# Moving the expert bias step of an eight-expert MoE kernel from ScalarE to VectorE

## The chip, the cores and the metric

The kernel runs on one core of a Trainium2 chip, as one program with one launch. The metric is the device time of one execution in microseconds (us), and the time of a kernel is the median of its runs. Engines are named as the profile names them: PE is TensorE, DVE is VectorE, ACT is ScalarE, POOL is GpSimd, SP is the engine that issues most of the transfers.

## The reference

The input x has 2 x 2048 tokens of 512 channels. It is normalised, and then goes two ways: through a selective state-space layer (convolution, projections, and a recurrence over time with 16 states per channel), and through a mixture of eight experts with two of them chosen for each token and 1024 places for each expert. The output is x plus the product of the two ways. The part that the change touches is the experts' second layer:

```python
h = jax.nn.gelu(jnp.einsum('ecd,edh->ech', disp, fc1_w) + fc1_b[:, None, :], approximate=False)
eo = jnp.einsum('ech,ehd->ecd', h, fc2_w) + fc2_b[:, None, :]
y = jnp.zeros((S, D), x.dtype)
for s in range(K):
    g = (gate_vals[:, s] * valid_l[s].astype(gate_vals.dtype)).astype(x.dtype)
    y = y + g[:, None] * eo[idx[:, s], pos_safe_l[s]]
```

With h of an expert multiplied in four quarters of 512 hidden units, a token's row is gate x fc2_b plus four terms gate x (h quarter x fc2_w quarter).

## The kernel before

There are three stages: `front` (normalisation, routing, projections), `main_loop`, and `tail` (the last elementwise work). `main_loop` takes most of the time. It goes over eight chunks e. Each chunk does one expert (1024 gathered rows, in 8 tiles of 128) and, beside it, one stretch of 512 tokens of the recurrence. A chunk has four quarters (`quarters`: one `first`, two in a loop, one `last`), and a quarter has 16 steps. The order of the work on each engine is written out by hand, and semaphores join the engines.

**PE.** Steps 0 to 7 of a quarter multiply the first layer (`l1`, twelve 512-column matmuls each, since each product is made of three), steps 8 to 15 the second layer (`l2`, into the PSUM tiles `pm`). After each step, `turn_h` (L768) transposes a piece of the recurrence's result from `abuf` (in the trace `a_sb`) into a PSUM tile `pt`. Every fourth `turn_h` waits for a pair of scans: the one after step 4n + 4 waits until `scans(2n + 1)` is done, so the one in step 12 waits for `scans(5)`, the one in step 0 of the next quarter for `scans(7)`, and the one in step 4 of the next quarter for that quarter's `scans(1)`. Before matmuls into a `pm` tile, PE also waits until DVE has read it (`acc_free`, from L1066).

**DVE.** On even steps `scans(i)` (L1078): two scans over `abuf` and `ub`. In steps 8 to 15 `add_part` (L1066): the tile of `part` += gate x `pm`. In every step `sum_up` (L1047 or L1049) reads `pt`. In steps 0 to 7 also `low_h` (L1058), and in the last quarter's steps 8 to 15 `low_x` (L1026).

**POOL.** Eight products `ub = u x brow` per quarter (L988); product i waits until `scans(i - 2)` is done. The low halves of the weights, `w2l` behind the product 2 and `w1l` ahead of product 0 (L977). In the first quarter also the indirect transfers that add the previous expert's eight tiles of `part` to the rows in memory (`add_tile`, L961; semaphores `added0` for tiles 0 to 3 and `added1` for tiles 4 to 7).

**ACT.** The exponentials for the scans (L888), Gelu (L911, L912), the high halves of the weights (`split_w`, L850), and in the first quarter, behind the last Gelu, `bias_part` (L866): it writes gate x fc2_b into the eight tiles of `part`, once the previous contents have been added to memory. ACT's next piece of work behind it is `split_w(it, 0)` of the next quarter. `add_part` of the first quarter waits for `biased`.

**SP.** It loads fc2_b of an expert (`b2`) behind a wait that all eight bias steps of the previous expert are done.

Of the kernel before, what the change touches and what calls it, by code (L numbers as in the profile page):

```python
# [29 lines left out]
ALU = mybir.AluOpType  # L30
ACT = mybir.ActivationFunctionType
AX = mybir.AxisListType.X
ds = bass.ds
# [15 lines left out]
TILES = CAP // P  # L49
# [42 lines left out]
def apart(eng, sem):  # L92

    eng.sem_inc(sem, 1)
# [518 lines left out]
def main_loop(nc, a, dr, keep):  # L613

    with ExitStack() as ctx:
# [7 lines left out]
        part = sb("part", [P, TILES, D])  # L623
        b2 = sb("b2_sb", [P, D])
# [12 lines left out]
        s_ = sems("m_", """ident raw_in w_hi w_lo x_got0 x_got1 x_got2 x_got3 x_turned x_hi x_lo l1 gelu h_free l2  # L637
            acc_free exp h_turned summed bmul scan b_in0 b_in1 d_in u_in0 u_in1 s_out0 s_out1 s_out2 s_out3
            b2_in staged add_staged added0 added1 cleared biased carried act_at dve_at pool_at sp_at""")
# [21 lines left out]
        def quarters(e, eng, quarter):  # L661


            quarter(e * NQ, 0, True, False)
            with eng.Fori(1, NQ - 1) as q:
                quarter(e * NQ + q, q, False, False)
            quarter(e * NQ + NQ - 1, NQ - 1, False, True)
# [167 lines left out]
        def _(act):  # L835
# [20 lines left out]
            def chunk(e):  # L856
                begins = isinstance(e, int)

                def bias_part(t):

                    if t % 4 == 0:
                        act.wait_ge(s_[f"added{t // 4}"], 64 * e + 64)
                        act.wait_ge(s_["b2_in"], 16 * e + 16)
                        apart(act, s_["act_at"])
                    gate = keep["gate"][:].rearrange("p e j -> p (e j)")[:, ds(TILES * e + t, 1)]
                    act.activation(part[:, t, :], b2[:], ACT.Copy, scale=gate).then_inc(s_["biased"], 1)  # L866

                def quarter(it, q, first, last):
                    def exp(i):

# [35 lines left out]
                    for g in range(2):  # L906
# [8 lines left out]
                        if g == 0:  # L915
                            for i in range(LATE, 8):
                                exp(i)
                    if first:
                        for t in range(TILES):
                            bias_part(t)  # L920

                quarters(e, act, quarter)


            for t in range(TILES):
                split_x(0, t, pm[:, t % 4, :])
                if t == 3:
                    split_w(0, 0)
            chunk(0)
            with act.Fori(1, NCH) as e:  # L930
                chunk(e)
# [83 lines left out]
        def _(dve):  # L1015
# [8 lines left out]
            def low_x(e, t, bank):  # L1024
                dve.wait_ge(s_["x_hi"], TILES * e + t + 1)
                dve.tensor_tensor(xTl[:, :, t * P:(t + 1) * P], bank.rearrange("p (k s) -> p k s", k=KT),  # L1026
                                  xTh[:, :, t * P:(t + 1) * P].bitcast(F32), ALU.subtract).then_inc(s_["x_lo"], 1)
# [26 lines left out]
            def chunk(e):  # L1054
                def low_h(it, s):
                    g, j = s // 4, s % 4
                    dve.wait_ge(s_["gelu"], 8 * it + s + 1)
                    dve.tensor_tensor(hl[:, g, j, :], pm[:, j, :], hh[:, g, j, :].bitcast(F32), ALU.subtract).then_inc(s_["h_free"], 1)  # L1058

                def add_part(it, t, first):  # L1060

                    gate = keep["gate"][:].rearrange("p e j -> p (e j)")[:, ds(8 * e + t, 1)]
                    if first:
                        dve.wait_ge(s_["biased"], TILES * e + t + 2)
                    dve.wait_ge(s_["l2"], 8 * it + t + 2)
                    dve.scalar_tensor_tensor(out=part[:, t, :], in0=pm[:, t % 4, :], scalar=gate, in1=part[:, t, :],  # L1066
                                             op0=ALU.mult, op1=ALU.add).then_inc(s_["acc_free"], 1)

                def quarter(it, q, first, last):

                    def scans(i):
                        m, h = i // 2, i % 2

                        dve.wait_ge(s_["exp"], 8 * it + i + 2)
                        dve.wait_ge(s_["bmul"], 8 * it + i + 5)
                        for k in range(2):
                            col = (q * NPQ + m) * KT + 2 * h + k
                            op = dve.tensor_tensor_scan(abuf[:, m, 2 * h + k, :], abuf[:, m, 2 * h + k, :], ub[:, h, k, :],  # L1078
                                                        state[:, ds(col, 1)], ALU.mult, ALU.add)
                        op.then_inc(s_["scan"], 1)  # L1080

                    for s in range(STEPS):
                        if s % 2 == 0:
                            scans(s // 2)
                        if s >= 8:
                            add_part(it, s - 8, first)
                        if not (first and isinstance(e, int) and s < LAG):
                            sum_up(e, q, s, first, last)
                        if s < 8:
                            low_h(it, s)  # L1090
                        elif last:
                            low_x(e + 1, s - 8, pt[:, (1 + 2 * (s - 8)) % 4, :])

                quarters(e, dve, quarter)
# [194 lines left out]
```

## Time and profile before

| What | Value |
|---|---|
| Time, median of 3 runs | 2164.58 us (2164.23, 2164.58, 2175.82) |
| Profiled execution | 2175.82 us, with a span of 2174.0 us from the first to the last instruction |
| Mean granted TensorE clock | 0.936 of full speed |
| PE busy | 1884.3 us, 87% |
| DVE busy | 1909.0 us, 88% |
| ACT busy | 1215.3 us, 56% |
| POOL busy | 1383.0 us, 64% |

Busy shares are averages over all stages. An instruction that stands still inside an engine, because something that it needs is held, counts as busy. In the rows, "idle before" and the name behind an arrow tell for how long the engine had nothing to run and what ended that.

### The profile page before, as it was taken

The numbers are of one execution on the slowest core, as the hardware profiler recorded it, in microseconds if no ns is written. First come the engines' busy times: TensorE is split into PE (matmuls) and PEld (weight loads), VectorE is DVE, ScalarE is ACT, GpSimd is POOL, SyncE is SP. The second block draws the span as 40 slices with busy tenths as digits, with TensorE's granted clock in tenths as the row PEclk, the third lists the DMA queues.
The fourth block names the chain that finished last, engine by engine and source line by source line (L and its number), as shares of the span: only waits on it lengthen the run. The fifth ranks groups of instructions, "written<-read, shape, count | busy, mean of one in ns | idle before, by whom it ended". The sixth has DMA issues, their size and how long they took to land. (4 is left out here: it accounts for less than half of the span.)

```text
span 2174.0 us, 30995 instructions
## 1 busy us (share of the span) xinstructions
PE 1884.3 (87%) x9160; PEld 1477.4 (68%) x9160; DVE 1909.0 (88%) x2038; ACT 1215.3 (56%) x1778; POOL 1383.0 (64%) x606
## 2 busy tenths in 40 slices
PE   6667829999999999999999999999999999999500
PEld 3223317888778788878887888788877887788400
DVE  6777938988998889898989998999899989988599
ACT  3265737656656665656565655665656565655121
POOL 1167748657866676667567756675667566766444
PEclk9877758999999999999999999999999999999855
DMA  9623344214421451235124412441244124321597
GB/s 290 238 44 77 118 187 97 83 58 140 96 80 63 136 117 63 68 128 116 63 68 133 116 58 68 147 102 58 73 142 102 58 79 152 89 75 62 133 320 248
DMA packets 89192, 246.96 MB, mean 114 GB/s; under 512 B 13296, under 2 KB 14320, under 8 KB 77808
## 3 DMA queue, kind: packets, MB, share of 16 engines
q1 hardware_dynamic: 70640, 207.30, 28.2%
q0 software_dynamic: 18176, 37.83, 9.6%
q8 instruction: 72, 1.18, 0.2%
q14 instruction: 48, 0.39, 0.1%
q10 hardware_dynamic: 256, 0.26, 0.1%
HBM read 173.66 MB, written 71.70 MB: 113 GB/s over the span
## 5 line engine op out<-in xcount | busy, mean ns | idle before, releaser
L988 POOL TENSOR_TENSOR ub_sb<-u_sb,brow_sb 128x1024 f32<-128x1024 f32 x256 | 639.7, 2499 | 410.2 <-DVE a_sb L1078 406.3
L1078 DVE TENSOR_TENSOR_SCAN a_sb<-a_sb,state,ub_sb 128x512 f32<-128x512 f32 x512 | 884.5, 1767 | 11.6 <-issue 7.7
L738 PE MATMUL pm<-xTh,w1l 128*128 128x512 f32 x1024 | 424.2, 414 | 11.8 <-DVE xTl L1026 5.3
L738 PE MATMUL pm<-w2h,hl 128*128 128x512 f32 x1024 | 423.9, 414 | 0.0
L740 PE MATMUL pm<-xTh,w1h 128*128 128x512 f32 x1024 | 402.8, 393 | 0.0
L740 PE MATMUL pm<-w2h,hh 128*128 128x512 f32 x1024 | 402.5, 393 | 0.0
L739 PE MATMUL pm<-w2l,hh 128*128 128x512 f32 x1024 | 399.5, 390 | 0.0
L739 PE MATMUL pm<-xTl,w1h 128*128 128x512 f32 x1024 | 399.3, 390 | 0.0
L1049 DVE SCALAR_TENSOR_TENSOR s_acc<-pt,ct_keep,s_acc 128x512 f32<-128x512 f32 x480 | 352.1, 734 | 27.1 <-PE pt L768 26.2
L888 ACT ACTIVATE a_sb<-delta_sb,neg_a_keep 128x512 f32<-128x512 f32 x512 | 330.1, 713 | 6.5
L768 PE MATMUL pt<-m_ident,a_sb 128*128 128x128 f32 x2048 | 308.2, 273 | 25.5 <-DVE a_sb L1078 17.8
L768 PEld LDWEIGHTS pt<-m_ident,a_sb 128*128 128x128 f32 x2048 | 250.6, 139 | 100.4 <-issue 24.0
L911 ACT ACTIVATE hh<-pm,b_keep 128x512 fp32r<-128x512 f32 x256 | 176.1, 688 | 176.3 <-PE pm L740 172.1
L1058 DVE TENSOR_TENSOR hl<-pm,hh 128x512 fp32r<-128x512 f32 x256 | 174.4, 681 | 73.4 <-ACT pm L912 69.4
L738 PEld LDWEIGHTS pm<-xTh,w1l 128*128 128x128 f32 x1024 | 193.6, 189 | 44.4 <-issue 8.3
L740 PEld LDWEIGHTS pm<-xTh,w1h 128*128 128x128 f32 x1024 | 192.8, 188 | 44.0
L740 PEld LDWEIGHTS pm<-w2h,hh 128*128 128x128 f32 x1024 | 192.6, 188 | 43.5
L739 PEld LDWEIGHTS pm<-xTl,w1h 128*128 128x128 f32 x1024 | 194.1, 190 | 32.8
L739 PEld LDWEIGHTS pm<-w2l,hh 128*128 128x128 f32 x1024 | 194.0, 189 | 32.8
L738 PEld LDWEIGHTS pm<-w2h,hl 128*128 128x128 f32 x1024 | 193.4, 189 | 30.8
L977 POOL TENSOR_TENSOR w2l<-w_raw,w2h 128x2048 fp32r<-128x2048 f32 x32 | 176.9, 5527 | 55.2 <-ACT w2h L850 55.2
L1066 DVE SCALAR_TENSOR_TENSOR part<-pm,gate_keep,part 128x512 f32<-128x512 f32 x256 | 186.8, 730 | 27.8 <-PE pm L740 27.8
(130 smaller groups left out, 2139.9 us busy)
## 6 DMA issues: line engine op xcount, KB each, us to landing
w_raw<-in_w SPq DMA_DIRECT2D x64, 1024.0 KB, 5.0
brow_sb<-b_chunks SPq DMA_DIRECT2D x128, 256.0 KB, 3.5
moe_rows<-zeros_sb SPq DMA_DIRECT2D x5, 2048.0 KB, 16.8
xin_sb<-in_x SPq DMA_DIRECT2D x8, 1024.0 KB, 6.3
xn_rows<-xn_sb SPq DMA_DIRECT2D x8, 1024.0 KB, 8.5
delta_chunks<-ln_sb SPq DMA_DIRECT2D x8, 1024.0 KB
u_chunks<-u_now_sb SPq DMA_DIRECT2D x16, 512.0 KB, 4.7
delta_sb<-delta_chunks SPq DMA_DIRECT2D x8, 1024.0 KB, 7.8
```

Of the source, the lines that this page charges most:

```text
L738: pe.matmul(out, sl, mh, start=start, stop=False)
L739: pe.matmul(out, sh, ml, start=False, stop=False)
L740: return pe.matmul(out, sh, mh, start=False, stop=stop)
L768: mm = pe.transpose(pt[:, bank(s, last), kt * P:(kt + 1) * P], abuf[:, m, kt, tb * P:(tb + 1) * P], ident[:])
L888: op = act.activation(abuf[:, m, kt, :], delta[:, kt, :], ACT.Exp, scale=keep["neg_a"][:].rearrange("p n k -> p (n k)")[:, ds(col, 1)])
L911: act.activation(hh[:, g, j, :], pm[:, j, :], ACT.Gelu, bias=bias)
L977: pool.tensor_tensor(lo[:].rearrange("p k f -> p (k f)"), raw[:], hi[:].rearrange("p k f -> p (k f)").bitcast(F32), ALU.subtract).then_inc ...
L988: pool.tensor_tensor(ub[:, h], u[:, 2 * h:2 * h + 2, :], brow[:, m % 2:m % 2 + 1, :].to_broadcast([P, 2, CH]), ALU.mult).then_inc(s_["bmul ...
L1049: dve.scalar_tensor_tensor(out=acc, in0=h, scalar=c, in1=acc, op0=ALU.mult, op1=ALU.add).then_inc(s_["summed"], 1)
L1058: dve.tensor_tensor(hl[:, g, j, :], pm[:, j, :], hh[:, g, j, :].bitcast(F32), ALU.subtract).then_inc(s_["h_free"], 1)
L1066: dve.scalar_tensor_tensor(out=part[:, t, :], in0=pm[:, t % 4, :], scalar=gate, in1=part[:, t, :], op0=ALU.mult, op1=ALU.add).then_inc(s_[ ...
L1078: op = dve.tensor_tensor_scan(abuf[:, m, 2 * h + k, :], abuf[:, m, 2 * h + k, :], ub[:, h, k, :], state[:, ds(col, 1)], ALU.mult, ALU.add)
```

## The change

`bias_part` leaves ACT, with its waits and its semaphore increment. In its place `add_part` of the first quarter issues a `tensor_scalar` on DVE, which multiplies `b2` by the gate column and writes the same tile of `part`, directly ahead of the instruction that adds to that tile. The two waits (`added`, `b2_in`) stand ahead of it for tiles 0 and 4. The wait for `biased` stays, and is now a wait of DVE for its own instruction just issued.

```diff
@@ -856,15 +856,6 @@
-                def bias_part(t):
-
-                    if t % 4 == 0:
-                        act.wait_ge(s_[f"added{t // 4}"], 64 * e + 64)
-                        act.wait_ge(s_["b2_in"], 16 * e + 16)
-                        apart(act, s_["act_at"])
-                    gate = keep["gate"][:].rearrange("p e j -> p (e j)")[:, ds(TILES * e + t, 1)]
-                    act.activation(part[:, t, :], b2[:], ACT.Copy, scale=gate).then_inc(s_["biased"], 1)
-
@@ -915,9 +906,6 @@
-                    if first:
-                        for t in range(TILES):
-                            bias_part(t)
 
                 quarters(e, act, quarter)
 
@@ -1061,6 +1049,11 @@
 
                     gate = keep["gate"][:].rearrange("p e j -> p (e j)")[:, ds(8 * e + t, 1)]
                     if first:
+
+                        if t % 4 == 0:
+                            dve.wait_ge(s_[f"added{t // 4}"], 64 * e + 64)
+                            dve.wait_ge(s_["b2_in"], 16 * e + 16)
+                        dve.tensor_scalar(part[:, t, :], b2[:], gate, None, ALU.mult).then_inc(s_["biased"], 1)
                         dve.wait_ge(s_["biased"], TILES * e + t + 2)
                     dve.wait_ge(s_["l2"], 8 * it + t + 2)
```

## Rows read from the trace of the kernel before

**Rows 1.** Stretches of the span: busy us of each engine, PE's clock, DMA.

```profile
600.00:800.00 200.00, 195.45 (x992) 161.23 (x990) 181.31 (x190) 117.65 (x172) 135.46 (x55) 1.00 0.33 97
```

**Rows 2.** Timeline of PE, main loop: instructions before which it sat idle.

```profile
402.55 0.65 PE L768 MATMUL pt<-m_ident,a_sb 128*128 128x128 f32 x4 [0.37 <-DVE a_sb L1078]
...
601.97 0.65 PE L768 MATMUL pt<-m_ident,a_sb 128*128 128x128 f32 x4 [0.36 <-DVE a_sb L1078]
616.07 0.65 PE L768 MATMUL pt<-m_ident,a_sb 128*128 128x128 f32 x4 [1.12 <-DVE a_sb L1078]
...
1883.66 0.65 PE L768 MATMUL pt<-m_ident,a_sb 128*128 128x128 f32 x4 [0.39 <-DVE a_sb L1078]
1897.76 0.65 PE L768 MATMUL pt<-m_ident,a_sb 128*128 128x128 f32 x4 [1.10 <-DVE a_sb L1078]
```

**Rows 3.** Timeline of DVE, chunk 1, first quarter from step 8 and beyond.

```profile
582.43 0.72 DVE L1066 SCALAR_TENSOR_TENSOR part<-pm,gate_keep,part 128x512 f32<-128x512 f32 x1
583.07 0.74 DVE L1049 SCALAR_TENSOR_TENSOR s_acc<-pt,ct_keep,s_acc 128x512 f32<-128x512 f32 x1
...
585.05 2.44 DVE L1078 TENSOR_TENSOR_SCAN a_sb<-a_sb,state,ub_sb 128x512 f32<-128x512 f32 x2
587.41 0.72 DVE L1066 SCALAR_TENSOR_TENSOR part<-pm,gate_keep,part 128x512 f32<-128x512 f32 x1
...
590.03 6.76 DVE L1078 TENSOR_TENSOR_SCAN a_sb<-a_sb,state,ub_sb 128x512 f32<-128x512 f32 x2
...
599.33 2.44 DVE L1078 TENSOR_TENSOR_SCAN a_sb<-a_sb,state,ub_sb 128x512 f32<-128x512 f32 x2
...
632.26 0.75 DVE L1066 SCALAR_TENSOR_TENSOR part<-pm,gate_keep,part 128x512 f32<-128x512 f32 x1 [0.43 <-PE pm L740]
```

**Rows 4.** Timeline of POOL, the same stretch.

```profile
582.60 2.57 POOL L988 TENSOR_TENSOR ub_sb<-u_sb,brow_sb 128x1024 f32<-128x1024 f32 x1
587.57 2.42 POOL L988 TENSOR_TENSOR ub_sb<-u_sb,brow_sb 128x1024 f32<-128x1024 f32 x1 [2.41 <-DVE a_sb L1078]
590.89 4.80 POOL L977 TENSOR_TENSOR w1l<-w_raw,w1h 128x2048 fp32r<-128x2048 f32 x1 [0.90 <-ACT w1h L850]
```

**Rows 5.** Timeline of ACT, the same stretch.

```profile
574.01 2.55 ACT L866 ACTIVATE part<-b_sb,gate_keep 128x512 f32<-128x512 f32 x4
586.45 2.56 ACT L866 ACTIVATE part<-b_sb,gate_keep 128x512 f32<-128x512 f32 x4 [9.88 <-DMA moe_rows<-part,add_now]
588.91 1.90 ACT L850 ACTIVATE w1h<-w_raw 128x2048 fp32r<-128x2048 f32 x1
```

**Rows 6.** One line each: TENSOR_SCALAR instructions, ns min/median/max.

```profile
L1184 DVE TENSOR_SCALAR t_o<-t_x,mean_keep,rstd_keep x32: 536/540/547, 2063.0 to 2160.6; 128x512 f32<-128x512 f32 x32
L580 DVE TENSOR_SCALAR back_sb<-za_sb x16: 673/683/2254, 120.6 to 289.1; 128x1024 f32<-128x1024 f32 x16
L1047 DVE TENSOR_SCALAR s_acc<-pt,ct_keep x32: 717/726/743, 351.2 to 1858.6; 128x512 f32<-128x512 f32 x32
```

**Rows 7.** Timeline of the front stage, DVE and POOL.

```profile
99.82 1.92 DVE L502 TENSOR_SCALAR conv_sb<-xnT_sb,chan_sb 128x512 f32<-128x512 f32 x4
...
120.60 1.28 DVE L580 TENSOR_SCALAR back_sb<-za_sb 128x1024 f32<-128x1024 f32 x2
121.91 1.22 DVE L584 TENSOR_TENSOR back_sb<-za_sb,back_sb 128x1024 f32<-128x1024 f32 x1
...
215.59 5.34 POOL L445 TENSOR_TENSOR u_now_sb<-ln_sb,xnT_sb 128x1024 f32<-128x1024 f32 x2 [4.88 <-DVE ln_sb L592]
216.50 5.81 DVE L502 TENSOR_SCALAR conv_sb<-xnT_sb,chan_sb 128x512 f32 x4
```

**Rows 8.** Timeline of the tail: DVE and POOL started close together.

```profile
2088.55 1.22 DVE L1189 TENSOR_TENSOR t_o<-t_o,t_s 128x1024 f32<-128x1024 f32 x1
2088.71 3.25 POOL L1169 TENSOR_TENSOR t_o<-t_o,t_D 128x1024 f32<-128x1024 f32 x1 [3.33 <-DVE t_o L1184]
```

**Rows 9.** Stretches of chunk 0: busy us of PE, its granted clock, DMA.

```profile
356.00:359.00 3.00, 1.71 (x8) 1.00 0.53 108
...
360.00:366.00 6.00, 4.90 (x14) 0.50 1.02 230
```

## The prediction

> **What bounds the kernel now.** I first read the stretches of the main loop. PE is busy 195.45 of 200 us at full clock, and DVE 181.31 of 200 [rows 1]: PE sets the pace on the average, and DVE is so near to it that the question is where in a chunk DVE is the later of the two. For that I read PE's timeline for every instruction before which PE sat idle. Two such waits come back in each chunk, both of `turn_h` for a scan [rows 2]: one in step 0 of the second quarter (waits for `scans(7)` of the first quarter, 0.36 us at 601.97) and one in step 4 of it (waits for `scans(1)`, 1.12 us at 616.07). The second is there in all eight chunks, from 402.55 to 1897.76, the first in seven. A wait that is not zero means no slack: at that place PE starts when DVE is done. Third, DVE's own timeline: from the first quarter's step 8 to 632.26, where it first waits for PE again [rows 3], DVE has no idle time. So between these two points the chain that sets the end runs over DVE, and the added instructions stand in the middle of it. The waits that ACT has in the bias step (9.88 us [rows 5]) are on an engine with much room.
>
> **What is removed.** Eight activations of ACT per chunk, 2.55 + 2.56 us, and the wait of 9.88 us for the added rows [rows 5]. No row of DVE or PE waits for them. One thing follows from them: the high half of the next weights came at 588.91, behind the bias steps, and POOL waited 0.90 us for it before it made the low half [rows 4]. Without the bias steps that half is ready some 15 us earlier, and POOL goes on directly. Worth: nothing by itself, as PE never waits for the low half.
>
> **What is moved and costs nothing.** The waits of tiles 0 and 4 for `added` and `b2_in`: ACT passed the first by 574.01 and the second by 586.45, while DVE comes to tile 0 at 582.43 and to tile 4 after 596.7 (590.03 + 6.76) [rows 3, 5]. They are 8 and 10 us early. Without that cover DVE would stand until then, and PE with it. SP's load of `b2` waits for the eighth bias step of the chunk before, now up to a quarter later than before, still more than 100 us early in a chunk of 213.6. What is queued behind the waits on DVE is all its work; nothing in it is late by them.
>
> **What is added.** Eight `tensor_scalar` per chunk on DVE, 128x512, SBUF to SBUF, one scalar column. The trace has no such form with one column. Nearest: the same shape with two scalar columns, 540 ns [rows 6]. Below: half of the 128x1024 form without a column, 0.34 us. Above: the form that reads PSUM, 0.73 us. I take 0.54, as shape, memory and scalar kind are those of the nearest row. Independent ones follow each other every 0.48 us (four in 1.92 [rows 7]), but here the next instruction waits for this one's result, so the overlap is lost and a gap of about 0.03 us is added (120.60 + 1.28 to 121.91 [rows 7]). I take 0.58 us per tile, 8 x 0.58 = 4.6 us per chunk if nothing else happens.
>
> The Trainium skill ("VectorE: DVE Perf Modes", section on the TRN2 errata) gives 58 + columns / mode factor cycles at 0.96 GHz, which for 512 columns in the two-port mode is an estimate of 0.33 us. The row of this shape has 536 ns as its least [rows 6], and I go by the row; by the page the sum below would be some 0.21 x 8 = 1.7 us per chunk less.
>
> **The clash with POOL.** This is the larger part. Four `tensor_scalar` that take 1.92 us alone took 5.81 us while POOL ran a product [rows 7], so this form stands still while POOL computes from SBUF. So do the scans: a pair takes 2.44 us, and 6.76 us where POOL's L977 runs beside it [rows 3, 4]. The instructions that lie between the scans now, L1066 and L1049, read PSUM and keep 0.72 to 0.74 us while POOL's product runs. The present order fits exactly: a pair of scans, then four PSUM instructions in 2.62 us (587.41 to 590.03), under which POOL's product of 2.42 us runs, because it is released by the pair's end (587.57). A period is 4.98 us (585.05 to 590.03).
>
> After the change, counted from the start of a pair: bias tile 1 starts at 2.36, ahead of POOL, as the instruction behind the pair starts 0.16 us before the product (587.41 against 587.57); where the two start like that in the tail, POOL waits and DVE does not (3.25 us for POOL, 1.22 for DVE [rows 8]). POOL then runs from 2.9 to about 5.25. DVE: 2.36 + 0.58, two PSUM instructions of 0.65 to 4.25, and bias tile 2 stands still until 5.2; then 0.54, its two PSUM instructions, and the next pair starts at 7.06. Instead of 4.98: +2.1 us, of which 1.2 is work and 0.9 is standing still.
>
> There are four such pairs of steps. In the second, POOL's L977 (4.7 us) follows its product at once. Before, it held up the second scan of `scans(6)` (6.76 - 2.44 = 4.3 us); after, it holds bias tile 3: 2.9 + 2.35 + 4.7 = 9.95, next pair at 11.8. This and the following pair together: 11.8 + 7.06 = 18.9 us against 14.28 (585.05 to 599.33), +4.6. Sum: 2.1 + 4.6 + 2.1 = 8.8 us, I take 8.7 per chunk. `scans(7)` of the first quarter comes 6.7 us late and `scans(1)` of the next 8.7. The slack there is none, so PE is late by as much. DVE catches up after that as now, because PE is late too.
>
> The Trainium skill ("SBUF — State Buffer", section "SBUF: two separate sides") describes this as an exclusive lock on a port pair that VectorE and GpSimd share: who starts first has it for the whole instruction. The rows agree (5.81 against 1.92 us). A further page ("Perfetto Trace Analysis", "Optimizing Scalar/DVE Operations") advises to offload from a saturated DVE to Scalar, which is the opposite of this change.
>
> **Sum.** 8 chunks x 8.7 = 70 us. The profiled execution took 2175.82 us (span 2174.0 and 1.8 around it) and would take 2246. It is 11 us above the other two runs and the median 2164.58; against the median the sum is 2234.
>
> **Rivals.**
> - *No standing still for POOL.* Only the work counts, 4.6 us x 8 = 37 us: 2202; with 0.48 per tile 31 us, 2196. For it: POOL's waits may shift the products out of the way. Against: each product is released by the pair of scans just ahead.
> - *The clock falls.* PE's stops grow to 2 to 7 us. In chunk 0 a stop of 3.39 us at 361.10 was followed by a clock of 0.50 over about 6 us [rows 9], some 3 us of work lost. If it falls behind step 4 of the second quarter, where PE has no later wait, it adds 3 us per chunk: 8 x 3.2 = 26 us, 2260. Against: if it falls at step 0, the wait at step 4 swallows it.
> - *POOL takes its product ahead of bias tile 1.* Then tile 1 stands for 2.4 us and a period becomes 8.6 us, the two around L977 22 us: 14.8 us per chunk, 118 us, 2283. Against: the order of 587.41 and 587.57.
> - *Hidden.* DVE's extra work falls into slack, 2165. Against: PE's waits for DVE in all eight chunks.
> - *Faster.* With the high half early, POOL's L977 starts right at its product's end (590.0) level with `scans(6)`; if the scans go first, L977 lies under the 2.6 us of PSUM instructions and only 2.0 of its 4.3 us are left. That gains 2.3 us x 8 = 18 us, 2146. It decides only if a bias tile costs DVE less than 2.3 / 8 = 0.29 us.
>
> **How the numbers follow.** Forecast 0.60, no standing still 0.14, clock 0.13, POOL first 0.05, hidden 0.05, faster 0.03. The likeliest gives 2234. The range 2196 to 2262 takes in the first three, 0.87. A change of 0.5% (11 us) is about what a measurement of this kernel can tell from none. Slower by more than that 0.92, within it 0.05, faster 0.03.
>
> **What the profile after would show.** `tensor_scalar` x64 in `add_part`, every second one about 0.54 us, every second longer (1.4 us, one per chunk some 6 us), and the scans of the first quarter's second half at 2.4 us, the 6.76 gone. DVE busy up by about 70 us. PE's wait for `scans(7)` grown from 0.36 to several us, with new waits ahead of it, together with that of step 4 8 to 9 us more per chunk; chunks of 222 us instead of 213.6 (1883.66 less 601.97, over six [rows 2]). ACT's idle time larger, and nobody waiting for it. Wrong if all the new instructions take about 0.54 us (then 2202), or if PE's waits in the second quarter stay as they are.

## The result, and the profile after

The median after is 2215.31 us (six runs, 2211.73 to 2223.63), against 2165.11 us before (six runs, 2163.17 to 2175.82): 50.2 us more. The ratio over all executions on record is 1.0228, with a 95% interval of 1.0204 to 1.0253. The forecast of 2234 was 70 us slower; the range of 2196 to 2262 holds the result.

The first rows of the page of the kernel after (busy us of each engine, share of the span, instructions):

```profile
span 2220.3 us, 30939 instructions
...
PE 1890.7 (85%) x9160; PEld 1483.9 (67%) x9160; DVE 1955.3 (88%) x2102; ACT 1177.1 (53%) x1714; POOL 1383.9 (62%) x606
```

DVE's busy time grew by 46.3 us, which is what the span grew by (2220.3 less 2174.0). The engines' shares hardly moved; a share says nothing of such a change. The new instructions, in one line of the kernel after (ns min/median/max, first and last start):

```profile
L1056 DVE TENSOR_SCALAR part<-b_sb,gate_keep x64: 452/836/1193, 366.8 to 1929.2; 128x512 f32<-128x512 f32 x64
```

The least and the most are far apart for one shape. The durations fall in two groups of 32, one at 0.45 to 0.53 us and one at 1.15 to 1.19, and the median of 836 ns lies between them: no instruction took it. DVE's timeline after, in the same stretch as [rows 3] (L1071 is the scans, L1059 the instruction that adds, L1037 `sum_up`):

```profile
586.80 0.50 DVE L1056 TENSOR_SCALAR part<-b_sb,gate_keep 128x512 f32<-128x512 f32 x1
...
591.20 2.45 DVE L1071 TENSOR_TENSOR_SCAN a_sb<-a_sb,state,ub_sb 128x512 f32<-128x512 f32 x2
593.57 0.47 DVE L1056 TENSOR_SCALAR part<-b_sb,gate_keep 128x512 f32<-128x512 f32 x1
594.07 0.75 DVE L1059 SCALAR_TENSOR_TENSOR part<-pm,gate_keep,part 128x512 f32<-128x512 f32 x1
594.74 0.74 DVE L1037 SCALAR_TENSOR_TENSOR s_acc<-pt,ct_keep,s_acc 128x512 f32<-128x512 f32 x1
595.40 1.18 DVE L1056 TENSOR_SCALAR part<-b_sb,gate_keep 128x512 f32<-128x512 f32 x1
...
597.94 5.36 DVE L1071 TENSOR_TENSOR_SCAN a_sb<-a_sb,state,ub_sb 128x512 f32<-128x512 f32 x2
603.23 0.45 DVE L1056 TENSOR_SCALAR part<-b_sb,gate_keep 128x512 f32<-128x512 f32 x1
...
607.57 2.45 DVE L1071 TENSOR_TENSOR_SCAN a_sb<-a_sb,state,ub_sb 128x512 f32<-128x512 f32 x2
...
614.28 2.45 DVE L1071 TENSOR_TENSOR_SCAN a_sb<-a_sb,state,ub_sb 128x512 f32<-128x512 f32 x2
```

and POOL's in the same stretch (L976 the product, L965 the low half `w1l`), beside [rows 4]:

```profile
593.73 2.56 POOL L976 TENSOR_TENSOR ub_sb<-u_sb,brow_sb 128x1024 f32<-128x1024 f32 x1 [4.18 <-DVE a_sb L1071]
596.26 4.79 POOL L965 TENSOR_TENSOR w1l<-w_raw,w1h 128x2048 fp32r<-128x2048 f32 x1
603.38 2.55 POOL L976 TENSOR_TENSOR ub_sb<-u_sb,brow_sb 128x1024 f32<-128x1024 f32 x1 [2.33 <-DVE a_sb L1071]
```

Read the two together. The bias tile at 593.57 starts ahead of the product and takes 0.47 us. The one at 595.40 meets the product, which ends at 596.29, and takes 1.18 us. It is then served *ahead* of L965, which is issued at 596.26: it does not stand for it. The 4.79 us of L965 fall on the scans at 597.94 instead, which take 5.36 us, less than the 6.76 us of [rows 3], since part of L965 now lies under PSUM instructions.

The last pair of [rows 3] ends where the next quarter's first scans start, in the kernel before at:

```profile
604.31 2.44 DVE L1078 TENSOR_TENSOR_SCAN a_sb<-a_sb,state,ub_sb 128x512 f32<-128x512 f32 x2
```

From the starts of the scans, the pairs of steps are:

| From one pair of scans to the next | before | after | difference | predicted |
|---|---|---|---|---|
| from the end of `scans(4)` to `scans(5)` | 2.62 (582.43 to 585.05) | 4.40 (586.80 to 591.20) | +1.78 | +2.1 |
| `scans(5)` to `(6)` | 4.98 | 6.74 | +1.76 | +4.6 with the next |
| `scans(6)` to `(7)`, with the low half | 9.30 | 9.63 | +0.33 | |
| `scans(7)` to the next quarter's `(0)` | 4.98 | 6.71 | +1.73 | +2.1 |
| Sum per chunk | | | +5.60 | +8.8 |

PE's timeline after, where it sat idle in two of the chunks, beside [rows 2]:

```profile
604.52 0.50 PE L738 MATMUL pm<-xTh,w1l 128*128 128x512 f32 x1 [0.50 <-DVE part L1059]
610.22 0.76 PE L768 MATMUL pt<-m_ident,a_sb 128*128 128x128 f32 x4 [2.68 <-DVE a_sb L1071]
...
626.03 0.65 PE L768 MATMUL pt<-m_ident,a_sb 128*128 128x128 f32 x4 [1.24 <-DVE a_sb L1071]
...
1485.39 0.65 PE L768 MATMUL pt<-m_ident,a_sb 128*128 128x128 f32 x4 [2.67 <-DVE a_sb L1071]
...
1501.21 0.86 PE L768 MATMUL pt<-m_ident,a_sb 128*128 128x128 f32 x4 [2.85 <-DVE a_sb L1071]
```

The wait in step 0 grew from 0.36 to 2.68 us. The wait in step 4 looks unchanged in the first of these chunks (1.24 us) and is 2.85 us in the other. The difference is the clock. Stretches of the kernel after (PE's, PEld's, DVE's, ACT's and POOL's busy us, PE's granted clock, DMA):

```profile
611.00:613.00 2.00, 2.00 (x6) 1.52 (x6) 1.96 (x4) 0.00 (x0) 1.63 (x1) 0.50 0.04 8
1486.00:1488.00 2.00, 2.00 (x11) 1.62 (x10) 2.00 (x3) 0.00 (x0) 1.84 (x1) 1.00 0.04 8
...
1502.00:1506.00 4.00, 4.00 (x13) 3.10 (x12) 4.00 (x6) 1.41 (x3) 1.53 (x1) 0.64 0.29 71
...
1648.00:1652.00 4.00, 4.00 (x14) 3.04 (x13) 2.78 (x5) 2.09 (x3) 2.64 (x3) 0.57 0.22 19
```

A clock of 0.50 is the lower level, 1.2 GHz. Where it fell behind the stop in step 0, PE lost the time before step 4 and waited less there, so nothing was added. Where it fell behind step 4, as at 1502, no wait follows that could swallow it.

A chunk from one step 0 to the next takes 218.6 to 218.9 us (the first 218.83, 610.22 to 829.05), a regular one before 213.1 to 213.4: +5.6, as the table has it, or 45 us for eight. Two chunks are longer, 222.04 and 220.20 us (1485.39 to 1707.43 to 1927.63). In both the clock fell behind step 4, to 0.64 over 1502 to 1506 and 0.65 over 1724 to 1728, and each time PE's way from step 4 to its next wait is 1.6 us longer (139.42 us from 1501.21 on, against 137.79 from 626.03 on). In the first of them it fell a second time, behind a wait of 1.80 us at 1647.33 (0.57 over 1648 to 1652), which is the other 1.6 of its 3.2 us. In chunk 0 it fell behind step 4 too (0.59 over 406 to 410). The kernel before has one such fall, behind a wait of 1.86 us at 973.97, in a chunk of 214.89 us. Four falls less one, at 1.6 us each, are 5 us.

So 45 us are DVE's stretch and about 5 are the clock. The sum is not exact: the two profiled executions differ by 46.3 us and the medians by 50.2. Of that difference 2.1 us lie ahead of the change, as PE waits for the first scans of chunk 0 at 361.10 before and at 358.96 after.

### The profile page after: what moved, and what is told of

The parts are those of the page before. It is cut to its first block and busy times, and to the rows that moved or that the text cites. A ratio compares the mean times of both kernels' runs of the same rounds, so it can differ in the third digit from the quotient of the medians.

```text
span 2220.3 us, 30939 instructions
## 1 busy us (share of the span) xinstructions
PE 1890.7 (85%) x9160; PEld 1483.9 (67%) x9160; DVE 1955.3 (88%) x2102; ACT 1177.1 (53%) x1714; POOL 1383.9 (62%) x606
## 3 DMA queue, kind: packets, MB, share of 16 engines
q8 instruction: 72, 1.18, 0.2%
## 5 line engine op out<-in xcount | busy, mean ns | idle before, releaser
L976 POOL TENSOR_TENSOR ub_sb<-u_sb,brow_sb 128x1024 f32<-128x1024 f32 x256 | 642.6, 2510 | 463.0 <-DVE a_sb L1071 460.2
L1071 DVE TENSOR_TENSOR_SCAN a_sb<-a_sb,state,ub_sb 128x512 f32<-128x512 f32 x512 | 876.6, 1752 | 12.1 <-issue 7.8
L738 PE MATMUL pm<-xTh,w1l 128*128 128x512 f32 x1024 | 429.4, 419 | 14.9 <-DVE part L1059 6.5
L1037 DVE SCALAR_TENSOR_TENSOR s_acc<-pt,ct_keep,s_acc 128x512 f32<-128x512 f32 x480 | 353.1, 736 | 28.3 <-PE pt L768 27.4
L768 PE MATMUL pt<-m_ident,a_sb 128*128 128x128 f32 x2048 | 311.2, 275 | 54.0 <-DVE a_sb L1071 46.3
L738 PEld LDWEIGHTS pm<-xTh,w1l 128*128 128x128 f32 x1024 | 196.4, 192 | 50.2 <-DVE part L1059 8.6
L872 ACT ACTIVATE state<-a_sb,going_keep 128x4 f32 (+1 forms) x96 | 28.6, 298 | 362.3 <-PE pt L768 362.3
L1059 DVE SCALAR_TENSOR_TENSOR part<-pm,gate_keep,part 128x512 f32<-128x512 f32 x256 | 188.5, 736 | 30.7 <-PE pm L740 28.3
```

What stands on the lines that cost most here:

```text
L738: pe.matmul(out, sl, mh, start=start, stop=False)
L768: mm = pe.transpose(pt[:, bank(s, last), kt * P:(kt + 1) * P], abuf[:, m, kt, tb * P:(tb + 1) * P], ident[:])
L976: pool.tensor_tensor(ub[:, h], u[:, 2 * h:2 * h + 2, :], brow[:, m % 2:m % 2 + 1, :].to_broadcast([P, 2, CH]), ALU.mult).then_inc(s_["bmul ...
L1037: dve.scalar_tensor_tensor(out=acc, in0=h, scalar=c, in1=acc, op0=ALU.mult, op1=ALU.add).then_inc(s_["summed"], 1)
```

## The experiments

Each ratio compares the kernel with the kernel before, run beside it, with its 95% interval. The edits show the lines that matter, and "..." stands for lines left out.

| Run (executions) | Median, us | Before, us | Ratio |
|---|---|---|---|
| no_bias (11) | 2173.09 | 2164.59 | 1.0038 [1.0025, 1.0051] |
| both (4) | 2215.50 | 2164.59 | 1.0233 [1.0199, 1.0268] |
| psum (4) | 2196.16 | 2164.59 | 1.0145 [1.0116, 1.0174] |
| pairs (4) | 2255.41 | 2164.59 | 1.0412 [1.0377, 1.0446] |
| ahead (4) | 2189.02 | 2164.95 | 1.0113 [1.0097, 1.0130] |
| tiles_0_3 (4) | 2182.25 | 2164.95 | 1.0084 [1.0067, 1.0101] |
| tiles_4_7 (4) | 2201.64 | 2164.95 | 1.0168 [1.0151, 1.0185] |
| middle (5) | 2218.07 | 2164.95 | 1.0243 [1.0226, 1.0261] |
| early_high (12) | 2170.46 | 2167.58 | 1.0010 [0.9973, 1.0048] |
| act_start (12) | 2167.41 | 2167.58 | 1.0000 [0.9968, 1.0032] |
| half_add (7) | 2157.32 | 2163.27 | 0.9974 [0.9963, 0.9986] |

### ACT's side alone (no_bias), and the change without it (both)

`no_bias` takes the bias steps from ACT and puts none on DVE; the first quarter writes `part` with one multiplication.

```diff
-                    act.activation(part[:, t, :], b2[:], ACT.Copy, scale=gate).then_inc(s_["biased"], 1)
...
+                        dve.tensor_scalar(part[:, t, :], pm[:, t % 4, :], gate, None, ALU.mult).then_inc(s_["acc_free"], 1)
+                        return
...
```

> The bias is left out: ScalarE has no bias step, VectorE has none either (its first instruction on a tile of part writes gate x pm). Only ScalarE's side of the change is left, the high half of the next weights being ready early. Theory 1 (the cost is all in VectorE's eight instructions, ScalarE's side is worth nothing): 2165 us like the kernel before, within 0.5%. Rival (the early high half lets POOL's L977 slip under the PSUM instructions, 2.3 us per chunk): 2147 us. Rival (the changed order on ScalarE costs part of the loss): 2175 or more.

`both` is the kernel after, with eight activations left on ACT behind the same waits. They write a tile that nobody reads.

```diff
-                    act.activation(part[:, t, :], b2[:], ACT.Copy, scale=gate).then_inc(s_["biased"], 1)
+                    act.wait_ge(s_["idled"], TILES * e + t + 1)
+                    act.activation(idle[:, t % 2, :].rearrange("p (j k) -> p j k", k=P), ident[:].unsqueeze(1).to_broadcast([P, 4, P]), ACT.Copy, scale=gate).then_inc(s_["idled"], 1)
...
+                        dve.tensor_scalar(part[:, t, :], b2[:], gate, None, ALU.mult).then_inc(s_["biased"], 1)
```

> As after the change on VectorE, but ScalarE keeps eight activations of the same size with the same waits, which write to a tile that nobody reads. Theory 1: 2215 us as after the change, perhaps 1 us per chunk more, as POOL's L977 comes 0.9 us later again. Rival (a saving of 1 to 2 us per chunk after the change came from the early high half): 2225 to 2235 us.

Measured: `no_bias` is 8.5 us slower than before, though it does less. `both` is as slow as the kernel after (2215.50 against 2215.31), and its rows are the same: L981, its `w1l`, runs 4.80 us from 585.19 and the scans take 5.37 us from 586.87, where after has 4.79 and 5.36. The high half is made behind the eight activations again (ACT ends it at 583.78), but DVE's stretch is longer now, so it is ready ahead of L981 and POOL does not wait for it. So no part of the 50 us is seen to come from ACT's side, in either direction. Alone it does cost something. DVE's timeline in `no_bias`, the pair around the low half:

```profile
582.76 2.46 DVE L1072 TENSOR_TENSOR_SCAN a_sb<-a_sb,state,ub_sb 128x512 f32<-128x512 f32 x2 [1.95 <-POOL ub_sb L976]
...
587.90 9.13 DVE L1072 TENSOR_TENSOR_SCAN a_sb<-a_sb,state,ub_sb 128x512 f32<-128x512 f32 x2
```

and POOL's:

```profile
584.88 5.33 POOL L976 TENSOR_TENSOR ub_sb<-u_sb,brow_sb 128x1024 f32<-128x1024 f32 x2
589.72 5.04 POOL L965 TENSOR_TENSOR w1l<-w_raw,w1h 128x2048 fp32r<-128x2048 f32 x1
```

POOL came later to its products here, behind its transfers for `add_tile`, so DVE waited for a product, and the scans at 587.90 met a product and the low half in a row. Why POOL is later in the chunk without ACT's bias steps was not followed up, and the kernel also differs in its first instruction on `part`, so which of the two makes the 8.5 us is not shown.

### The work without the clash (psum)

The kernel before, with eight instructions added on DVE at the same places. They read 352 columns of PSUM, so that each costs about what a bias tile costs, but does not stand still for POOL.

```diff
+                    if first:
+                        dve.wait_ge(s_["idled"], TILES * e + t + 1)
+                        dve.tensor_scalar(idle[:, t % 2, 0:IDLE], pm[:, t % 4, 0:IDLE], gate, None, ALU.mult).then_inc(s_["idled"], 1)
```

> The kernel before, with eight more instructions per chunk on VectorE at the same places, 352 columns read from PSUM (about 0.48 us start to start each), whose result nobody reads. They lengthen VectorE's chain as the bias instructions do, but need not stand still for POOL. Theory 1 (work plus standing still for POOL's product): each pair of steps 1.0 us longer in place of 1.76, 3.8 us per chunk, 2196 us; the instructions keep their 0.5 us throughout. Rival (only the number and length of instructions counts, the standing still is made good elsewhere): 2210 to 2215 us.

Measured: 2196.16, which is 31.6 us more. DVE's timeline in `psum`:

```profile
578.72 2.44 DVE L1083 TENSOR_TENSOR_SCAN a_sb<-a_sb,state,ub_sb 128x512 f32<-128x512 f32 x2
581.09 0.55 DVE L1070 TENSOR_SCALAR idle<-pm,gate_keep 128x352 f32<-128x352 f32 x1
581.56 0.73 DVE L1071 SCALAR_TENSOR_TENSOR part<-pm,gate_keep,part 128x512 f32<-128x512 f32 x1
...
582.88 0.57 DVE L1070 TENSOR_SCALAR idle<-pm,gate_keep 128x352 f32<-128x352 f32 x1
...
584.69 5.99 DVE L1083 TENSOR_TENSOR_SCAN a_sb<-a_sb,state,ub_sb 128x512 f32<-128x512 f32 x2
...
600.16 2.44 DVE L1083 TENSOR_TENSOR_SCAN a_sb<-a_sb,state,ub_sb 128x512 f32<-128x512 f32 x2
```

and a stretch of it, as above:

```profile
815.00:819.00 4.00, 4.00 (x13) 3.23 (x12) 4.00 (x6) 0.39 (x1) 1.92 (x1) 0.57 0.13 38
```

Each costs 0.47 to 0.49 us from start to start (581.09 to 581.56, 582.88 to 583.37), and 64 of them are 31 us. That this is so near to the 31.6 measured is chance. An ordinary pair is 5.97 us (578.72 to 584.69), one full us more than before. But the low half's hold is shorter, 5.99 here in place of 6.76 and 5.80 in later chunks, so a chunk grows by 3.2 us here and by 3.0 in the later ones: 24 to 25 us for eight. Chunks in which the clock stays at 1.00 take 216.0 to 216.2 us against 213.2, which agrees; four others take 217.8 to 219.7 us, with the clock at 0.57 to 0.64 behind a wait, as at 815. So DVE's work in this stretch is paid at about four fifths of its length, and the rest of the 31.6 us is there with a clock that falls more often.

### Where in the pair the bias tiles stand (pairs, ahead)

`pairs` is the kernel after with both bias tiles of a pair directly behind the scans.

```diff
+                        if t % 2 == 0:
+                            gates = keep["gate"][:].rearrange("p e j -> p (e j)")
+                            for v in (t, t + 1):
+                                dve.tensor_scalar(part[:, v, :], b2[:], gates[:, ds(8 * e + v, 1)], None, ALU.mult).then_inc(s_["biased"], 1)
```

> As after the change, but the bias instructions of tiles t and t + 1 stand together directly behind the pair of scans, ahead of POOL's next product. Theory 1: neither stands still, POOL's product starts 0.9 us late and lies under the PSUM instructions; each pair of steps about 1.0 us longer than before the change in place of 1.76, so 2190 to 2197 us. Rival (only work counts, or the wait of VectorE for its own instruction): 2210 to 2215 us.

Measured: 2255.41, 40 us more than after. This expectation failed, and the reason is in two timelines of `pairs`. DVE's:

```profile
587.58 2.44 DVE L1074 TENSOR_TENSOR_SCAN a_sb<-a_sb,state,ub_sb 128x512 f32<-128x512 f32 x2
589.95 2.99 DVE L1059 TENSOR_SCALAR part<-b_sb,gate_keep 128x512 f32<-128x512 f32 x2
```

and POOL's:

```profile
590.10 2.55 POOL L976 TENSOR_TENSOR ub_sb<-u_sb,brow_sb 128x1024 f32<-128x1024 f32 x1 [5.37 <-DVE a_sb L1074]
```

Two bias tiles take 2.99 us where two alone take about 0.92. POOL is released 0.15 us after the first has started. It does not wait for both: it gets its turn between them, and the second stands until the product ends at 592.65 and is done at 592.94. The period is 7.91 us (587.58 to 595.49) against 6.74 after, where two PSUM instructions lie between the tiles and cover most of the product. DVE and POOL take turns from one instruction to the next. The four pairs of a chunk account for 28 of the 40 us; the rest is there with the clock, which was at 0.50 from 624 to 630, where PE came out of a stop of 3.98 us in step 4, and fell there in every chunk.

`ahead` puts one tile of a pair ahead of the scans and the other directly behind them, so that neither should meet the product.

```diff
+                def bias(e, t):
...
+                    dve.tensor_scalar(part[:, t, :], b2[:], gate, None, ALU.mult).then_inc(s_["biased"], 1)
...
+                        if t % 2 == 0:
+                            bias(e, t)
...
+                        if first and s >= 8 and s % 2 == 0:
...
+                            bias(e, s - 7)
                         if s % 2 == 0:
                             scans(s // 2)
```

> As after the change, but the bias instruction of each odd tile is issued ahead of the pair of scans (POOL's product is over by then), that of each even tile behind the pair (ahead of POOL's next product), so the same eight instructions, none of them while POOL computes. Theory 1 (work plus standing still where POOL and VectorE take turns on a port): none stands still, each 0.46 us, a pair of steps about 1.0 us longer than before the change in place of 1.74; 2190 to 2198 us, as with the eight PSUM instructions. Rival (the place among the instructions does not matter): 2215 us.

Measured: 2189.02, 26 us better than after and 24 worse than before. The new instructions in `ahead`, in one line:

```profile
L1050 DVE TENSOR_SCALAR part<-b_sb,gate_keep x64: 452/469/4450, 352.7 to 1895.3; 128x512 f32<-128x512 f32 x64
```

DVE's timeline in `ahead`, with the first bias tile of the chunk, and from the low half to the pair behind it:

```profile
570.77 2.39 DVE L1050 TENSOR_SCALAR part<-b_sb,gate_keep 128x512 f32<-128x512 f32 x1
...
584.49 4.42 DVE L1050 TENSOR_SCALAR part<-b_sb,gate_keep 128x512 f32<-128x512 f32 x1
588.83 2.45 DVE L1073 TENSOR_TENSOR_SCAN a_sb<-a_sb,state,ub_sb 128x512 f32<-128x512 f32 x2
591.21 0.46 DVE L1050 TENSOR_SCALAR part<-b_sb,gate_keep 128x512 f32<-128x512 f32 x1
...
594.34 0.48 DVE L1050 TENSOR_SCALAR part<-b_sb,gate_keep 128x512 f32<-128x512 f32 x1
594.73 2.45 DVE L1073 TENSOR_TENSOR_SCAN a_sb<-a_sb,state,ub_sb 128x512 f32<-128x512 f32 x2
```

Six of the eight tiles of a chunk take 0.46 to 0.48 us. The other two stand: the first for a product (2.37 to 2.40 us, and 3.57 in the first chunk) and one for the low half (4.42 us here). The scans behind each of the two then do not: `scans(4)` takes 2.45 us in place of 4.35 (at 578.15 in the kernel before), and `scans(6)` 2.45 in place of 6.76. Each hold is paid once, whoever pays. An ordinary period is 5.90 us (588.83 to 594.73), 0.92 over that of before, which is the bare work of two tiles. A regular chunk takes 216.4 us, 3.2 more than before, so about 26 us for eight are bare work. Against the kernel after, the order alone gives back 26 us, of which the chunks' rows show 2.4 us each, 19 in all; the rest is there with a clock that falls less often, three times from chunk 0's second quarter on in place of nine.

### Half of the tiles at a time (tiles_0_3, tiles_4_7)

Tiles 0 to 3 on DVE and 4 to 7 left on ACT, and the reverse (then `t >= 4`, and `range(4)`):

```diff
-                        for t in range(TILES):
+                        for t in range(4, TILES):
                             bias_part(t)
...
+                        if t < 4:
...
+                            dve.tensor_scalar(part[:, t, :], b2[:], gate, None, ALU.mult).then_inc(s_["biased"], 1)
```

> Tiles 0 to 3 get their bias on VectorE, tiles 4 to 7 on ScalarE as before the change. Theory 1: two pairs of steps 1.76 us longer, and since VectorE is late by then, POOL's L977 holds up the scans 1.4 us less: 2.1 us per chunk, 2182 us. Rival (half of the instructions, half of the loss): 2190 us.

> Tiles 4 to 7 get their bias on VectorE, tiles 0 to 3 on ScalarE. Theory 1: POOL's L977 comes with no delay against scans that are not late, which costs about 1 us per chunk as in the kernel without a bias, and two pairs of steps get 1.74 us longer: 4.5 us per chunk, 2200 us. Rival (half of the loss): 2190 us.

Measured: 17.3 us and 36.7 us more than before, together 54.0 against the 50.2 of the change. Both halves have four tiles per chunk, and yet one costs twice the other, so the price is of the place, not of the tile. DVE's timeline in `tiles_4_7`:

```profile
585.82 6.76 DVE L1087 TENSOR_TENSOR_SCAN a_sb<-a_sb,state,ub_sb 128x512 f32<-128x512 f32 x2
592.51 0.46 DVE L1070 TENSOR_SCALAR part<-b_sb,gate_keep 128x512 f32<-128x512 f32 x1
...
594.33 1.18 DVE L1070 TENSOR_SCALAR part<-b_sb,gate_keep 128x512 f32<-128x512 f32 x1
```

With no bias tiles ahead of it the low half holds the scans for the full 6.76 us, as before, and all four tiles come on top. In `tiles_0_3` part of their price is given back by the shorter hold (5.38 us), as in the kernel after.

That explains only part of the factor of two. The table compares the stretch from the end of `scans(4)` to the next quarter's `scans(0)` in chunk 1, which before is 21.88 us, with the measured times. The last column has how often the clock fell in the profiled execution, from chunk 0's second quarter to the end of the main loop, where the kernel before has one fall:

| Run | Stretch grows by, us | Times eight | Measured | Clock falls |
|---|---|---|---|---|
| tiles_0_3 | 2.2 | 17 | 17 | 2 |
| psum | 3.2 | 25 | 32 | 9 |
| tiles_4_7 | 3.5 | 28 | 37 | 12 |
| after | 5.6 | 45 | 50 | 9 |
| pairs | 9.1 | 73 | 91 | 14 |

Where the clock hardly falls (`tiles_0_3`), the stretch alone gives the time. Where it falls often, the time is longer by 5 to 18 us, though some falls lie ahead of a wait that swallows them. That the clock makes the whole of this remainder is argued from these rows, not shown by a run of its own.

### At another place (middle)

The first quarter multiplies only. The bias is added in the later steps of the second and third quarter, where, by the prediction's last sentence on the sum, DVE "catches up".

```diff
+                        rows = part[:].rearrange("p t d -> p (t d)")[:, ds(tile * D, D)]
+                        dve.scalar_tensor_tensor(out=rows, in0=b2[:], scalar=gates[:, ds(8 * e + tile, 1)], in1=rows,
+                                                 op0=ALU.mult, op1=ALU.add).then_inc(s_["biased"], 1)
```

> The bias is taken out of the first quarter (its first instruction on a tile writes gate x pm) and added by VectorE in steps 12 to 15 of the second and third quarters, eight two-input instructions per chunk of about 0.7 us that can stand still for POOL too. Theory 1 (the place in the chunk decides: behind step 8 of the second quarter VectorE has caught up with TensorE and waits for it): the extra work is hidden, 2165 to 2180 us, the upper part being the 8 us that the early high half costs. Rival (VectorE at 88% is so near the bound that work anywhere costs its time): 8 x (0.7 to 1.4) x 8 = 45 to 90 us more, 2210 to 2255 us.

Measured: 2218.07, no better than after. This failed too. The instructions in `middle`, in one line:

```profile
L1065 DVE SCALAR_TENSOR_TENSOR part<-b_sb,gate_keep,part x64: 719/1088/1459, 429.9 to 2036.0; 128x512 f32 x64
```

PE's timeline in `middle`, where it sat idle in chunk 1's second half:

```profile
671.48 0.65 PE L768 MATMUL pt<-m_ident,a_sb 128*128 128x128 f32 x4 [1.89 <-DVE a_sb L1081]
...
726.19 0.65 PE L768 MATMUL pt<-m_ident,a_sb 128*128 128x128 f32 x4 [1.91 <-DVE a_sb L1081]
```

The form with two SBUF tiles costs 0.72 us where it starts ahead of a product and 1.45 where it meets one, half of them each (the median of 1088 ns lies between), so four are 4.4 us per quarter. PE waits in step 4 of the third and fourth quarter, where before it had not, and the two waits are 3.8 us per chunk, 30 us for eight. The slack there, which the first idle time of DVE at 632.26 [rows 3] seemed to promise, is smaller than 4.4 us per quarter. The rest of the 53 us is not split: the first quarter here is that of `no_bias`, which costs 8.5 us by itself, and the clock fell behind both of the waits shown (0.57 over 672 to 676, 0.60 over 727 to 731). The profiled execution is the slowest of the five (2228.61; the fastest took 2205.30).

### Versions that might beat before (early_high, act_start, half_add)

`early_high`: the kernel before, with the high half for the second quarter made between bias tiles 3 and 4 (the rival "faster" by itself).

```diff
-                    if not (first and begins):
+                    if not (first and begins) and not second:
                         split_w(it, 0)
...
-                        for t in range(TILES):
+                        for t in range(4):
                             bias_part(t)
...
+                        split_w(it + 1, 0)
+                        for t in range(4, TILES):
+                            bias_part(t)
```

> The kernel before, with the high half of the second quarter's first-layer weights made between the bias of tile 3 and that of tile 4, some 12 us earlier, all else kept on its engine (ScalarE's loop over quarters is written out). Theory 1 as the kernel without a bias left it (the early high half lets POOL's L977 start right at the product's end, ahead of the scan that is waiting): 2170 to 2175 us. Rival (the 8 us of that kernel came from its changed first instruction on part or from the missing bias work): 2165 us.

Measured: 2170.46 against 2167.58, no difference that the interval can tell from none. The low half did come early (L981 at 581.52, 0.10 us ahead of the scans at 581.62), and these took 6.79 us all the same: POOL went first.

`act_start`: in the first quarter, the four instructions that start a sum (`sum_up` in steps 4 to 7) go to ACT.

```diff
+                    act.activation(s_acc[:, tb, :], pt[:, bank(s, False), :], ACT.Copy, scale=c).then_inc(s_["summed"], 1)
```

> The kernel before, with the four instructions per chunk that start the sums (steps 4 to 7 of the first quarter, s_acc = pt x c, 0.64 us start to start on VectorE) moved to ScalarE, the opposite of the change. Theory 1 (VectorE's chain through the first quarter and a half sets TensorE's waits there, so what leaves it is gained): up to 4 x 0.64 x 8 = 20 us, less where VectorE then meets POOL at another moment or waits for POOL's products: 2145 to 2160 us. Rival (VectorE's length counts only when it grows, as TensorE is the bound otherwise): 2165 us.

Measured: a ratio of 1.0000 [0.9968, 1.0032], with 2.6 us of DVE work less in each chunk (four of 0.64 to 0.66 us from start to start). The timeline of POOL in `act_start` has the reason:

```profile
587.32 2.31 POOL L972 DMA_INDIRECT moe_rows<-part,add_now  x1 [0.16 <-issue]
589.94 1.56 POOL L972 DMA_INDIRECT moe_rows<-part,add_now  x1 [0.30 <-issue]
590.95 2.97 POOL L999 TENSOR_TENSOR ub_sb<-u_sb,brow_sb 128x1024 f32<-128x1024 f32 x1
```

Between two products POOL issues the transfers of `add_tile`, and the scans at 584.76 (4.66 us) and 590.52 (5.67 us) stand for the products. Until step 8 POOL sets the pace, so DVE's saved time there is given back in the scans. The execution whose profile this is took 2196.42 us, 29 over the median, but its chunks without a fall of the clock take 213.1 and 213.5 us, as in the kernel before.

`half_add`: the kernel before, where the first quarter adds 256 of 512 columns of each tile, so half of its share is left out.

```diff
+                    w = D // 2 if first else D
+                    dve.scalar_tensor_tensor(out=part[:, t, 0:w], in0=pm[:, t % 4, 0:w], scalar=gate, in1=part[:, t, 0:w],
                                              op0=ALU.mult, op1=ALU.add).then_inc(s_["acc_free"], 1)
```

> The kernel before, with the first quarter's eight adding instructions on VectorE cut to 256 of their 512 columns (half of the first quarter's share of the experts' output is left out). That takes some 8 x 0.27 = 2.1 us per chunk out of VectorE's chain, all of it from step 8 on, where this chain sets TensorE's waits. Theory 1a (a pair of steps is bounded by what VectorE and POOL do in turns on their common port: 2.4 us of scans and 2.4 us of product in a period of 4.98, so PSUM instructions only fill the gap): next to nothing, 2160 to 2166 us. Rival 1b (VectorE's own length sets the period, in both directions): 2148 us.

Measured: 6 us less than before. Each instruction that adds is shorter by about 0.27 us (0.45 to 0.47 against 0.72 to 0.74), 17 us over 64. DVE's timeline in `half_add`, a pair of steps behind step 8:

```profile
571.53 2.90 DVE L1079 TENSOR_TENSOR_SCAN a_sb<-a_sb,state,ub_sb 128x512 f32<-128x512 f32 x2
...
576.43 2.74 DVE L1079 TENSOR_TENSOR_SCAN a_sb<-a_sb,state,ub_sb 128x512 f32<-128x512 f32 x2
...
581.18 6.77 DVE L1079 TENSOR_TENSOR_SCAN a_sb<-a_sb,state,ub_sb 128x512 f32<-128x512 f32 x2
```

The scans now take 2.74 to 2.90 us, not 2.44: the PSUM instructions between them (2.08 us, 574.35 to 576.43) are shorter than POOL's product (2.42 us), and the scans stand for the rest. The two periods here are 4.90 and 4.75 us in place of 4.98. So DVE's time in this stretch costs most of its price when it grows (`psum`) and gives back about a third when it shrinks.

## Why the prediction was right, and where it was wrong

**Right: the path.** Between step 8 of the first quarter and step 4 of the second DVE sets the end. The periods of the table sum to +5.60 us per chunk and the regular chunks grew by 5.6. `psum` shows it without the added standing still: 3.0 us per chunk by DVE's rows, and chunks of 216.0 to 216.2 us in place of 213.2.

**Right: the waits that moved, and ACT.** No row shows DVE waiting at tile 0 or 4, nor for `b2`. With ACT's instructions and waits put back (`both`) the time stays the same. But "nothing by itself" was wrong for ACT's side taken alone: `no_bias` is 8.5 us slower, with POOL's order shifted.

**Right in kind, too large: the ordinary pairs.** The bias tile ahead of the product and the one that stands for it are there in each ordinary pair, and the tile that does not stand takes 0.46 us, not 0.54. The prediction's own lower row was nearer (0.48, from [rows 7]). The other takes 1.17 us, so the standing still is 0.71, not 0.9. Such a pair is +1.78 and +1.73, not +2.1; for the first and the fourth that is 0.7 of the 3.2 us per chunk by which the sum was too large (8.8 against 5.6).

**Wrong: the low half.** The failed step is "after, it holds bias tile 3: 2.9 + 2.35 + 4.7 = 9.95". The two pairs around the low half were priced at +4.6 together, and the table has +2.09 (1.76 + 0.33), so 2.5 of the 3.2 us are here. The prediction took it that POOL, with its two instructions one behind the other, keeps DVE out for both. The row at 595.40 shows the waiting instruction served between them, and `pairs` shows the same of POOL between two of DVE's. With turns, bias tile 3 stands for 0.7 us and not 5.7 (from 4.25 to 9.95); its two PSUM instructions then lie under the low half, and the hold on the scans shrinks from 6.76 to 5.36 us.

The Trainium skill ("SBUF — State Buffer", section "SBUF: two separate sides") calls the sharing of this port an exclusive lock, held by whoever starts first for the whole instruction. The rows agree for the length of one instruction (1.18 us against 0.47), and in `pairs` the second tile is not done while the product runs (it ends 0.29 us behind it). The error lay in stretching it over two instructions in a row.

**Luck.** By its own terms the sum was 25 us too large (8.7 less 5.6, times eight), and the forecast only 19. The sum put nothing for the clock, and the 5 us that are there beside DVE's stretch made up for part of the error.

**The rivals.** "No standing still" gave 2202; the two groups in the x64 line, 0.46 and 1.17 us, speak against its mechanism, and `ahead` shows that an order without them gives back 26 us. Its time was nevertheless the nearer one (13 us too low, the forecast 19 too high), because the low half gave back much of what the standing still cost. Per chunk, four tiles stand for 0.71 us each (2.8 us), and the shorter hold gives back 1.4. "The clock falls" was real but smaller: behind step 4 in three of the eight chunks, at 1.6 us each and not 3.2, and some 5 us in all and not 26. "POOL takes its product ahead of bias tile 1" did not happen (593.57 against 593.73). "Faster" named the right place, the low half's hold, and `early_high` shows that an earlier start does not help, since POOL then goes first.

**Open.** Some rows don't fit plain turns. The scans at 587.90 in `no_bias` took 9.13 us, standing for a product and the low half in a row, and five more chunks of that run have the same (9.11 to 9.15); `scans(1)` at 553.76 in the kernel before took 9.03 us. In both, 2.27 us of the scans, which is all of their own work, lie behind the end of the second POOL instruction (594.76 to 597.03 in `no_bias`). The bias tile was let in at 595.40 and in `pairs`, and in `half_add` one scan of the pair at 581.18 seems to have been, as the product behind the low half took 3.31 us and not 2.42. What decides whether the waiting one is let in, no run tells. Nor is it shown what decides whether the clock falls behind a stop.

## What to carry to other kernels

Before work goes to VectorE, look up which of its stretches set another engine's waits, and price the new instructions there by what runs beside them on GpSimd: here 64 instructions cost some 26 us as work (3.2 us per chunk in `ahead`), 19 more as standing still, net of what the low half gave back, and about 5 that are there with the clock. The order within the stretch decides the second part and some of the third: an SBUF instruction next to another one gives GpSimd the turn between them, one that PSUM instructions separate is mostly covered. Time taken out of such a stretch comes back only until GpSimd's own work is the longer of the two.

## What was not expected of the hardware

- VectorE and GpSimd took turns at instruction ends, with the exceptions named above: two bias tiles side by side took 2.99 us with a product of 2.55 us let in between them, and a tile waiting for a product went ahead of the 4.79 us instruction issued behind it.
- A 128x512 `tensor_scalar` from SBUF took 0.46 us with one scalar column and one operation, and 0.54 with two of each [rows 6]; which of them makes the difference was not separated.
- A stop of PE of 2.6 to 2.7 us in step 0 was followed by 1.2 GHz in five of eight chunks (0.50 at 611) and not in the other three (1.00 at 1486), with rows that look alike otherwise. Where no later wait swallowed it, one such fall cost 1.6 us, and it came behind shorter stops too (1.80 us at 1647.33).
